# A fused attention and mixture-of-experts layer on one core: two pairs of score banks in the first group, a reordered prologue, and a reordered last pair of stages

**Profile.** How to read it: one execution, slowest core, us unless ns; L and a number is a source line. 1 busy time by engine, 2 the same in 40 slices (tenths; PEclk the granted TensorE clock), 3 DMA queues, 4 the chain that set the end, 5 groups by cost and what they waited for, 6 DMA issues and landing times.

```text
span 944.9 us, 22398 instructions
## 1 busy us (share of the span) xinstructions
PE 830.7 (88%) x7800; PEld 637.0 (67%) x7800; DVE 679.8 (72%) x1979; ACT 484.6 (51%) x842; POOL 513.9 (54%) x629
## 2 busy tenths in 40 slices
PE   4588989989889998999889999999989999989783
PEld 3566666767767676777667676767767676767562
DVE  6777777777686787777887787777876766766334
ACT  4412555555545455555555465555545555555540
POOL 4671556567464755657464655657454454534451
PEclk9999999999999999999999999999989999999996
DMA  7424051423315142333415142333415151422114
GB/s 204 123 71 117 22 133 35 101 65 92 88 43 117 55 118 79 94 104 88 119 54 128 55 126 71 92 107 90 106 48 124 36 131 41 110 63 58 47 37 134
DMA packets 103821, 83.30 MB, mean 88 GB/s; under 512 B 13919, under 2 KB 86757, under 8 KB 103712
## 3 DMA queue, kind: packets, MB, share of 16 engines
q1 hardware_dynamic: 94496, 64.92, 27.4%
q0 software_dynamic: 9216, 16.94, 5.6%
HBM read 31.30 MB, written 25.33 MB: 60 GB/s over the span
## 4 chain that ended last, share of the span: by engine, by line
PE 47%; DVE 33%; issue 9%; ACT 5%; POOL 4%; DMA 1%; DVEq 0%; POOLq 0%; ACTq 0%
PE Bk L1369 6%; PE Sc L1242 6%; PE A L1235 6%; DVE mx L952 5%; DVE bhid L988 4%; DVE bhid L985 4%; PE Y L1272 3%; PE M L1318 3%; DVE mx L951 3%; PE Bk L1357 3%; PE Bk L1347 2%; PE M L1185 2%; DVE res L1013 2%; PE Bk L1349 2%; ACT xghi L662 2%
## 5 line engine op out<-in xcount | busy, mean ns | idle before, releaser
L496 POOL TENSOR_SCALAR_AFFINE_SELECT pt<-pt 128x512 f32<-128x512 f32 x256 | 165.7, 647 | 320.8 <-ACT pt L643 320.5
L643 ACT ACTIVATE pt<-A 128x768 f32<-128x768 f32 x256 | 207.9, 812 | 89.9 <-PE A L1235 86.2
L480 POOL DMA_INDIRECT ychoice<-ysb,yidx x160 | 158.8, 992 | 41.7 <-issue 40.0
L952 DVE TENSOR_REDUCE mx<-Sc 128x2 f32<-128x512 f32 x256 | 174.1, 680 | 0.0
L951 DVE TENSOR_REDUCE mx<-Sc 128x2 f32<-128x256 f32 x256 | 107.7, 421 | 91.8 <-PE Sc L1242 91.5
L1235 PE MATMUL A<-qst,kst 32*128 32x256 f32 x1024 | 129.4, 329 | 19.0 <-DVE mx L952 15.0
L1228 PE MATMUL Sc<-kst,qst 32*128 32x256 f32 x1024 | 134.1, 341 | 7.4 <-DVE mx L952 6.3
L1242 PE MATMUL Sc<-later,ident_r 128*128 128x256 f32 x512 | 134.6, 346 | 0.0
L1235 PEld LDWEIGHTS A<-qst,kst 32*128 32x128 f32 x1024 | 78.5, 185 | 73.5 <-issue 59.3
L470 POOL DMA_INDIRECT byexp<-xn,slot_u x112 | 109.3, 976 | 31.3 <-issue 27.1
L1242 PEld LDWEIGHTS Sc<-later,ident_r 128*128 128x128 f32 x512 | 80.1, 197 | 36.2 <-issue 4.3
(11 more groups left out here) (206 smaller groups left out, 1615.5 us busy)
## 6 DMA issues: line engine op xcount, KB each, us to landing
xgb<-byexp SPq DMA_DIRECT2D x160, 65.0 KB
qst<-qkhi SPq DMA_DIRECT2D x64, 128.0 KB
kst<-qkhi SPq DMA_DIRECT2D x64, 128.0 KB
yl<-ychoice SPq DMA_DIRECT2D x26, 256.0 KB, 3.4
qst<-qklo SPq DMA_DIRECT2D x32, 128.0 KB
kst<-qklo SPq DMA_DIRECT2D x32, 128.0 KB
res<-in_L_attn_x SPq DMA_DIRECT2D x16, 256.0 KB, 3.0
out<-res SPq DMA_DIRECT2D x16, 256.0 KB, 2.3
```

What stands on the lines that cost most here:

```text
L480: nc.gpsimd.indirect_dma_start(out=ychoice[:], in_=ysb[k % 2][:, u, :], in_offset=None, out_offset=bass.IndirectOffsetOnAxis(ap=yidx[n % 2 ...
L496: nc.gpsimd.affine_select(out=diag, in_=diag, compare_op=ALU.is_ge, fill=0.0, base=0, pattern=[[0, 2], [0, 2], [1, P]], channel_multiplier ...
L643: nc.scalar.activation(pt[:, p % SLOTS], A[:, :, 0:3 * P], ACT.Exp, scale=SCALE).then_inc(exp_done, 1)
L952: nc.vector.reduce_max(own[:, QT * s + 1, j0:j0 + 2], Sc[:, :, 2 * P:4 * P], AX.X).then_inc(max_done, 1)
```

**Old kernel.**

| | us |
|---|---|
| median of 3 runs | 945.6 (943.88 to 951.74) |
| profiled execution, its own time | 946.67 |
| span of its profile | 944.9 |
| TensorE busy in the span | 830.7 (88%) |
| VectorE busy | 679.8 (72%) |
| GpSimd busy | 513.9 (54%) |
| ScalarE busy | 484.6 (51%) |

**Computes.**

```python
# x: [32, 256, 128] f32; 16 heads of 8; 8 experts, hidden 256, top 2
xn = layernorm(x)                                   # no scale, no shift
q, k, v = heads(xn @ Wq.T + bq), heads(xn @ Wk.T + bk), heads(xn @ Wv.T + bv)
attn = softmax(where(causal, q @ k.T / sqrt(8), -inf)) @ v
attention = attn @ Wo.T + bo
vals, idx = top_k(softmax(xn @ w_router), 2)        # per token
gates = vals / sum(vals)
y[e] = (silu(xn @ w1[e]) * (xn @ w3[e])) @ w2[e]
moe = sum over the 2 chosen e of gates[e] * y[e]
shared = (silu(xn @ sw1) * (xn @ sw3)) @ sw2
out = x + attention + moe + shared
```

**Change tried.**

- Group 0's scores by query alternate between `Sc` and `A`, and a beat waits for the maxima of the beat before last.
- In the prologue, group 0's routing stands ahead of the third and fourth groups' normalisation on VectorE; the subtraction for the shared expert's low weights goes from GpSimd to VectorE; the scaling of w2 goes from the end of ScalarE's prologue to beat 12 of stage 0; `later` is cast earlier.
- In stage 16 the five pairs take two beats each, at beats 2 to 13. Their down products go to bank `Sc`, so an up product waits for the copy of the hidden rows of the pair before instead of the copy of its result. No pair is left for stage 17.
- Group 15's base goes to the second bank of `Sc`: its shared products at beat 3 of stage 17, the output projection at beat 12.
- Groups 12, 13 and 14 are added at beats 4, 7 and 9 of stage 17, and group 15 at beat 13. In stages with one group to add, both choices stand as before, at beats 13 and 14.

```diff
--- before
+++ after
...
                 (("rk", r), r < GROUPS), (("v", n), n < GROUPS), (("oN", 2 * f), f >= 0),
                 (("su", 4 * n + 1), n < GROUPS), (("oN", 2 * f + 1), f >= 0), (("q", p), p < GROUPS),
                 (("mT", NC * n), n < GROUPS), (("k", p), p < GROUPS), (("onT", f), f >= 0),
-                (("base", f), f >= 0), (("xT", l), l < GROUPS), (("su", 4 * n + 2), n < GROUPS),
+                (("base", f), 0 <= f < GROUPS - 1), (("xT", l), l < GROUPS), (("su", 4 * n + 2), n < GROUPS),
                 (("su", 4 * n + 3), n < GROUPS)) if there]
         M_AT = {use: i for i, use in enumerate(M_USES)}
...
             return M[:] if p > 0 else A[:, 0] if o else Bk[:, 1]
+        def sc_bank(n, b):
+            return A if n == 0 and b % 2 == 1 else Sc
         def of_pair(p):
             g, r = divmod(p, SEQS * 2)
...
             return b ^ 1
+        LAST = GROUPS - 1
+        def y_bank(a):
+            return Sc[:, 0] if a == LAST else Bk[:, 0]
+        def base_bank(f):
+            return Sc[:, 1] if f == LAST else M[:]
+        def up_at(a):
+            return (2, 4, 6, 8, 10) if a == LAST else (2, 5, 8, 11, 14)
+        def turn_at(a):
+            return (3, 5, 7, 9, 11) if a == LAST else (3, 6, 9, 12, 15)
+        def down_at(a):
+            return (4, 6, 8, 10, 12) if a == LAST else (4, 7, 10, 13)
+        def out_at(a):
+            return (5, 7, 9, 11, 13) if a == LAST else (5, 8, 11, 14)
+        def send_at(a):
+            return (6, 8, 10, 12, 14) if a == LAST else (9, 10, 12, 15)
         def lg_bank(r):
             return M if r >= AHEAD else Y
...
                 nc.gpsimd.affine_select(out=diag, in_=diag, compare_op=ALU.is_ge, fill=0.0, base=0,
                                         pattern=[[0, 2], [0, 2], [1, P]], channel_multiplier=-1).then_inc(p_masked, 1)
-            def shared_lo():
-
-                pool.wait_ge(wexp_hi, 1)
-                nc.gpsimd.tensor_tensor(w13lo[:, 6:9], raw13[2], w13hi[:, 6:9].bitcast(F32), ALU.subtract)\
-                  .then_inc(wsh_split, 1)
-
             def x_lo(p):
                 pool.wait_ge(xT_split, p)
                 pool.wait_ge(xT_hi, p + 1)
...
             nc.gpsimd.memset(mcol[:], 0.0).then_inc(c_mcol, 1)
             inverse_deviation(2)
             inverse_deviation(3)
-            x_lo(1)
-            shared_lo()
             for t in range(NT):
                 scatter(0, t)
+            x_lo(1)
             for t in range(NT):
                 scatter(1, t)
             inverse_deviation(4)
...
             copy_logits(0)
             copy_x(1)
             x_hi(1)
+            exp_gap(0)
+            copy_logits(1)
             expert_hi(2)
             copy_x(2)
-            exp_gap(0)
-            copy_logits(1)
             copy_x(3)
             expert_hi(0)
             exp_gap(1)
...
             expert_hi(1)
             exp_gap(2)
             stack_start(1)
-            halve_w2()
             for n in range(GROUPS + 2):
                 a, f, p, r, l = n - 1, n - 2, n + 1, n + AHEAD, n + AHEAD + 1
                 own, pairs, finish = n < GROUPS, 0 <= a < GROUPS, f >= 0
                 for b in range(BEATS):
-                    if pairs and b in (3, 6, 9, 12, 15):
-                        tanh_blocks(NP * a + b // 3 - 1)
-                    if pairs and b in (4, 7, 10, 13):
-                        copy_hidden(NP * a + b // 3 - 1)
-                        tokens_hi(NP * a + b // 3)
-                    if pairs and b in (5, 8, 11, 14):
-                        copy_result(NP * a + b // 3 - 1)
-                    if b == 0 and finish:
+                    if pairs and b in turn_at(a):
+                        tanh_blocks(NP * a + turn_at(a).index(b))
+                    if pairs and b in down_at(a):
+                        q = down_at(a).index(b)
+                        copy_hidden(NP * a + q)
+                        if q < NP - 1:
+                            tokens_hi(NP * a + q + 1)
+                    if pairs and b in out_at(a):
+                        copy_result(NP * a + out_at(a).index(b))
+                    if b == 0 and 0 <= f < LAST:
                         copy_hidden(NP * a - 1)
-                    if b == 1 and finish:
+                    if b == 1 and 0 <= f < LAST:
                         copy_result(NP * a - 1)
                     if b == 2 and finish:
                         copy_o(f, 1)
...
                             exp_gap(r)
                     if b in (8, 10) and p < GROUPS:
                         qk_rounded(p, b // 2 - 4)
+                    if n == 0 and b == 12:
+                        halve_w2()
                     if b == 9 and own:
                         copy_max(n, 0)
                     if b == 11 and finish:
...
                 g, s, j0 = of_pair(other_pair(u))
                 dve.wait_ge(qk_scores, BEATS * n + u + 1)
                 own = mx[:, g // 2, :, :, g % 2]
-                nc.vector.reduce_max(own[:, QT * s, j0:j0 + 2], Sc[:, :, 0:P], AX.X).then_inc(max_done, 1)
-                nc.vector.reduce_max(own[:, QT * s + 1, j0:j0 + 2], Sc[:, :, 2 * P:4 * P], AX.X).then_inc(max_done, 1)
+                sc = sc_bank(n, u)
+                nc.vector.reduce_max(own[:, QT * s, j0:j0 + 2], sc[:, :, 0:P], AX.X).then_inc(max_done, 1)
+                nc.vector.reduce_max(own[:, QT * s + 1, j0:j0 + 2], sc[:, :, 2 * P:4 * P], AX.X).then_inc(max_done, 1)
             def split_max(n, c):
                 cols = mcol[:, c, :, 0:ROWS].rearrange("p t (h r) -> p r t h", r=PARTS)
...
                         dve.wait_ge(fin_done, FINAL * m + t + 1)
                     nc.vector.scalar_tensor_tensor(out=own[:, t, :], in0=yl_of(m)[:, c, t, :], scalar=gates[:, m, c, t:t + 1],
                                                    in1=own[:, t, :], op0=ALU.mult, op1=ALU.add).then_inc(fin_done, 1)
+            def shared_lo():
+                dve.wait_ge(wexp_hi, 1)
+                nc.vector.tensor_tensor(w13lo[:, 6:9], raw13[2], w13hi[:, 6:9].bitcast(F32), ALU.subtract)\
+                  .then_inc(wsh_split, 1)
             def expert_lo(k):
...
             norm_stats(2)
             qk_rest(0, 0)
             qk_rest(0, 1)
+            choose(0)
+            count_chosen(0)
             norm_apply(2)
             norm_stats(3)
-            choose(0)
-            count_chosen(0)
-            norm_apply(3)
+            dve.wait_ge(c_const, 3)
+            nc.vector.tensor_copy(later[:], later0).then_inc(c_mask, 1)
             gate(0)
             places(0)
+            norm_apply(3)
             choose(1)
             count_chosen(1)
             norm_stats(4)
+            shared_lo()
             gate(1)
             places(1)
             choose(2)
             count_chosen(2)
             gate(2)
             places(2)
-            dve.wait_ge(c_const, 3)
-            nc.vector.tensor_copy(later[:], later0).then_inc(c_mask, 1)
             values_start(0)
             dve.wait_ge(c_const, 9)
             for n in range(GROUPS + 2):
...
                             split_max(n, 0)
                     if b in (9, 11) and p < GROUPS:
                         qk_rest(p, b // 2 - 4)
-                    if b == 13 and finish:
+                    if b == 13 and finish and f < LAST:
                         add_base(f)
                     if b == 15 and own:
                         hidden_shared(n, 2)
-                    if pairs and b in (3, 6, 9, 12, 15):
-                        hidden_blocks(NP * a + b // 3 - 1)
+                    if pairs and b in turn_at(a):
+                        hidden_blocks(NP * a + turn_at(a).index(b))
                     if own:
                         row_maxima(n, b)
                     if b == 5:
...
                         expert_lo(b // 2 - 6)
                     if n == 0 and b == 15:
                         values_start(1)
-                    if b == 13:
+                    if b == 13 and f < LAST:
                         for m in finals(n):
                             add_choice(m, 0)
-                            if len(finals(n)) > 1:
-                                add_choice(m, 1)
-                    if b == 14 and len(finals(n)) == 1:
-                        add_choice(finals(n)[0], 1)
+                    if b == 14 and f < LAST:
+                        for m in finals(n):
+                            add_choice(m, 1)
+                    if f == LAST and b in (4, 7, 9, 13):
+                        m = finals(n)[(4, 7, 9, 13).index(b)]
+                        if m == LAST:
+                            add_base(m)
+                        add_choice(m, 0)
+                        add_choice(m, 1)
...
                 first, second = 0 <= n < GROUPS, 0 <= a < GROUPS
                 if second:
                     if a == 0 and b == 0:
-                        pe.wait_ge(qk_split, 2)
-                        pe.wait_ge(bias_ready, 2)
+                        pe.wait_ge(max_done, 2 * BEATS)
```

(81 more changed lines are left out.)

**After the run.** Faster: a run takes 1.4% less time than it did.

The changed kernel took 933.26 us (median of 4 runs, 932.73 to 933.96) beside 947.3 us (4 runs, 943.88 to 951.74) of the kernel before: a ratio of 0.9864, with an interval of 0.9826 to 0.9902. The span of its profile is 932.0 us, 12.9 us less than the 944.9 us of before. Its page gives nearly the same busy time on every engine: the work is the same, and it lies closer.

The account below looks back on a forecast made before the run. Fourteen middle stages, each about 52 us of nearly full TensorE, keep their work, so only the ends count: 4.5 + 4 + 5 + 5 = 18.5 us off, less 1 us for late loads, giving 928 us, range 919 to 937.

Parts of the forecast that it names:

- The prologue: Before the first scores: subtraction moved to VectorE and round 0 put ahead of a normalisation; 4 to 5 us off.
- The stretched neighbour: In the prologue: a neighbour of the routing's stretched comparisons, taken as stretched too; 1.1 us off.
- Group 0 with two pairs of banks: Group 0's 45.70 us: a second pair of banks lets TensorE and VectorE overlap instead of taking turns; 4 us off.
- a floor of 38 us: In group 0: TensorE's 38 us of work as the least time, with waits on the shared bank staying.
- The last ten blocks: Their 39.00 us: each pair's down product in another bank and two beats a pair; 3 us off.
- The end: Base and final additions: three groups and the base's hidden products move ahead; net 5 us off.
- a product off the chain: Last blocks: the product at 918.80 us leaves the final chain; 2 us off.
- two additions ahead: At the end: two groups' additions stand before the normalisations in VectorE's order, 2.1 us each; 4.2 us back.
- 3 us of shared products: At the end: the base's hidden products also move ahead; 3 us off.
- 1.2 us for loads: At the end: 0.2 us allowed for loads, and 1 us taken off the total gain for loads landing late.
- three additions off: At the end: three of the four groups added behind the base move ahead of it; 6.4 us off.
- The strongest way to the other side: Early additions wait for results and hold normalisations, group 0 stays bound by its shared bank; about 947 us, no separate chance.

**Why the prediction was right in sign and range, and 5 us too hopeful.**

The forecast was 928 us with a range of 919 to 937; the kernel took 933.26 us. Of 17.5 us forecast, 12.9 came between the two profiles (14.0 between the medians). The main cause of the gain is at the start: of these 12.9 us, 9.3 are there when stage 0 ends (first scores by key at 76.64 us for 85.97), and 4.4 come at the end, with 0.8 us lost between. The cause at the start is that TensorE and VectorE no longer wait for each other in group 0, and that the chain of the routing is shorter.

**The prologue: right, a little small.** The prediction took 4 to 5 us off, and 5.6 were measured (first scores at 34.68 us for 40.31). Two comparisons of the routing on VectorE, which had been stretched beside a subtraction on GpSimd (for the shared expert's low weights), went from 3.50 to 0.29 us. With that subtraction alone put back on GpSimd the first scores came at 36.23 us, so moving it is worth 1.55 us net, and the other 4.1 us come with the changed order of the prologue as a whole, whose parts were not run one by one. For the subtraction the prediction's terms are 3.2 us of stretching less 1.7 us on VectorE, that is 1.5 us, and that the measured value is the same is partly luck: in the new order GpSimd's subtraction falls on a later round of the routing and stretches a cast from 0.18 to 2.33 us, not the comparison. The stretched neighbour, for which 1.1 us were taken off (1.25 us for 0.16), stood beside another operation of GpSimd (1.26 us, 21.47 to 22.73 us) that the change also moved, so it belongs to the order. One part of the order was in no term: before, the first scores came 1.49 us behind the last product of the routing, as TensorE waited for the cast of `later` at the end of VectorE's program; with the cast earlier they come 0.31 us behind it. These 1.2 us are about what the prologue gave beyond the forecast.

**Group 0 with two pairs of banks: right.** 4 us were forecast, 3.7 measured in stage 0 (45.66 to 41.96 us). With one pair of banks put back alone, TensorE had 38.32 us of work in a stage 0 of 46.4 us, and the kernel took 941.8 us, of which 4.5 us are stage 0's. Six kernels with two pairs took 41.5 to 42.0 us for it. TensorE's busy time was taken as a floor of 38 us; in the changed kernel it is 36.50 us in 41.90.

**The last ten blocks: wrong.** The step was that stage 16 gets 3 us shorter, since each pair's down product has a bank of its own and two beats. The first four pairs do come every 6.1 us instead of about 8.3 (down products at 876.91, 883.01, 889.18 and 895.29 us; before, five between 885.41 and 918.80). The fifth comes only at 903.76 us, behind 3 us of products for group 14's base that stand ahead of it on TensorE. All the same the last pair's results are copied 35.1 us after the last copy of row maxima (ScalarE, beat 1 of stage 16) for 42.6. But the scores by key of beats 13 to 15, their exponentials and masks still follow, one each 1.4 to 1.5 us, and the last scores by key came 38.65 us after that mark for 37.67: not earlier, 1 us later. In that stretch TensorE's idle time fell by only 0.7 us (6.29 to 5.56), and 1.7 us of products of the last pair moved into it. Of the 7.5 us by which the results are copied earlier, 3.1 went into a wait: GpSimd masks in order, and the stores of those results, whose copy starts at 904.85 us, are issued at 909.16, behind the masks of beats 13 and 14, 4.3 us later for 1.2 before. The other 4.4 us are what the loads of the results, and the end, came earlier.

**The end: its terms near in size, but another chain binds.** Along the attention of group 15 the prediction took 3 us (stage 16) and 2 us (a product off the chain) up to the copy of group 15's attention outputs, which ran 43.3 us after the last copy of row maxima (913.04 us) for 44.0 before (922.26): 5 us forecast, 0.7 measured. From that copy to the addition of the base it had 2.4 us more (two additions ahead, 4.2 us, less 3 us of shared products, and 1.2 us for loads), and 2.5 were measured (10.71 to 13.19 us). From there to the end it took three additions off, 6.4 us, and 6.2 were measured (11.93 to 5.77 us). So along this path nearly all that is missing is the step on stage 16.

But in the changed kernel this path is no longer the one that binds. VectorE stands idle there for 9.62 us until group 12's results have landed; the loads of the results wait for the last indirect store, and the prediction put 1.2 us on them. Of the 19.4 us from the first load to the end, 3.8 pass until group 12 has landed, 10.9 are VectorE's work (four groups at 2.19 us, two normalisations at 0.77 and the base at 0.69), 1.9 are its wait for the base, and 2.8 lie between its end and the end of the span. With the stores of the last pair put ahead of two masks, and nothing else, loads and end both moved by 3.1 us, and the kernel took 929.64 us. With the three additions moved behind the normalisations instead, for which the prediction had charged 4.2 us, the end moved by 0.6 us: the work of VectorE behind the loads stays nearly the same. With both edits together VectorE waited for the attention again, and the end came 0.65 us later than with the early stores alone: the two chains are then level.

In the kernel before it was the other way round. VectorE stood idle for 6.92 us until the base was full at 932.95 us, 7.4 us after the first load (925.54); if group 12's results took the same 3.8 us to land there, which is an estimate, they were in 3.6 us earlier. That the stretch from the first load to the end is 19.4 us there too is coincidence. The change took three additions out from behind the base, and the loads became what binds.

Together the end was forecast at 10 us, less 1 for late loads, and gave 4.4. The start was forecast at 8.5 and gave 9.3. The 0.8 us between cannot be told from noise: those stages (fifteen, not fourteen as the prediction has it) varied by 6.7 us over the profiles of the eight kernels.

The strongest way to the other side was that group 0 stays bound by its shared bank and that additions wait for results in flight and hold the normalisations. The first did not come. The second wait is in the trace, VectorE idle for 9.62 us until the load of group 12 lands at 916.37 us, but taking it away moved the end by only 0.6 us.

**What to carry to other kernels.**

When a tail has two chains that meet, here attention on one side and stored results that are loaded again on the other, look at what ends the last long wait, and move the start of that chain alone to see whether the end follows; here it did, by 3.1 us of 3.1, and moving work about behind it gave 0.6 us. A stretch of the same length in several variants is a hint and no proof: here it was chance in the two kernels with the old end. Results that come early are worth nothing until the in-order engine that sends them gets to them, so a store that gates the end goes ahead of masks that do not. Two banks of scores instead of one pay where producer and consumer are each busy for most of a stage and strictly alternate (here 38.3 and 34.7 of 45.7 us).

**What the runs showed of the hardware.**

- A tensor operation on GpSimd holds back some of what VectorE starts beside it, until it ends, small as that is: a cast of 0.18 us took 2.33 us, and two comparisons of 0.29 us took 3.50. Maxima of 0.37 us and index searches of 0.16 us beside the same kind of operation kept their lengths. It goes the other way too, less strongly: in all six runs with the 1.75 us subtraction on VectorE one of GpSimd's indirect scatters beside it took 2.10 to 2.12 us instead of 0.96, and in the two with the subtraction on GpSimd none did (in the changed kernel the scatter ran 28.71 to 30.81 us, the subtraction 28.23 to 29.98). That the subtraction causes it is inferred from this, and no run doubled or removed it alone.
- The middle stages vary by several us with no edit in them. One place where it shows is the half stage with a batch's table, in windows of the kernel before and then of the changed one:

```profile
247.40:279.10 31.70, 26.84 (x233) 19.97 (x231) 24.40 (x72) 14.13 (x26) 17.64 (x21) 0.89 0.16 48
```

```profile
238.80:267.60 28.80, 24.05 (x233) 17.64 (x231) 24.18 (x73) 14.11 (x25) 17.79 (x20) 1.00 0.18 53
```

  The same 233 matmuls take 31.7 us at a mean granted clock of 0.89 and 28.8 us at 1.00. In the first, TensorE had waited 0.48 us for VectorE before 256.22 us, and in the stretch from 256 to 260 us its granted clock is 0.56 to 0.58, that is mostly the lower of the two levels (1.2 GHz), and from 264 us on it is 0.89 once more; the changed kernel waits 0.49 us at the same place and stays at 1.00 (2.4 GHz). The Trainium skill ("TensorE: Matmul & The Clock Gate", section "What's actually happening") has the clock set by how busy the array has been recently, and the moment of a change vary; the two profiles agree in so far as the same short wait was followed by the lower clock in one and not in the other. The eight products behind that wait took 2.00 us in the first and 1.16 us in the second. A difference of 3 us between two profiles of this kernel cannot be put down to an edit without more, least of all outside the edited stretch.
